# Layer 1's first convolution on two float32r parts of the features instead of three bf16 parts

### What does this kernel compute?

```python
def _gcn_conv(x, W, b, src, dst, n):
    xw = x @ W
    deg = jax.ops.segment_sum(jnp.ones(src.shape[0], x.dtype), dst, num_segments=n)
    dinv = jnp.where(deg > 0, jax.lax.rsqrt(deg), 0.0)
    norm = dinv[src] * dinv[dst]
    agg = jax.ops.segment_sum(xw[src] * norm[:, None], dst, num_segments=n)
    return agg + b
...
x = jax.nn.relu(_gcn_conv(event_emb, W1, b1, src, dst, n))
```

### What was edited?

`Yp` becomes two float32r parts (`split2`), and each block is one matmul of 512 float32r columns. A matmul takes both operands in float32r, so ScalarE copies each adjacency tile from bf16 into one of two float32r buffers; an adjacency buffer is free for the next load once it is widened, no longer once it is multiplied. TensorE waits for VectorE's sums of two tiles back on every tile (before, on the first tile of each four, for those of the tile just before). VectorE adds two parts and Y. The queries QT are freed ahead of `gcn`, which makes room for the wide buffers.

```diff
+def split2(dve, nc, whole, parts):
+    nc.vector.tensor_copy(parts[0], whole)
+    dve.drain()
+    return nc.vector.tensor_tensor(parts[1], whole, parts[0], ALU.subtract)
...
-                split3(dve, nc, K.Y[:, tiles, 0:y_width], y_rest[:],
-                       [K.Yp[:, tiles, i * y_width:(i + 1) * y_width] for i in range(3)])
+                if y_scale is None:
+                    split3(dve, nc, K.Y[:, tiles, 0:y_width], y_rest[:],
+                           [K.Yp[:, tiles, i * y_width:(i + 1) * y_width] for i in range(3)])
+                else:
+                    split2(dve, nc, K.Y[:, tiles, 0:y_width],
+                           [K.Yp[:, tiles, i * y_width:(i + 1) * y_width] for i in range(2)])
...
+        wide = [m.sb(f"wide{i}", (ROWS, TILES * ROWS), F32R) for i in range(2)]
...
-            load_tiles(sp, adj, K.adj, arrived, done)
+            load_tiles(sp, adj, K.adj, arrived, widened)
+
+        @block.scalar
+        def _(act):
+            def tile(t, c, j):
+                act.wait_ge(arrived[c], (j + 1) * 32 + START)
+                act.wait_ge(done, t - 1 + 2)
+                nc.scalar.activation(wide[c % 2][:], adj[c][:], ACT.Copy).then_inc(widened, 1)
+            four_by_four(act, tile)
...
-                pe.wait_ge(arrived[c], (j + 1) * 32 + START)
-                pe.wait_ge(used, (t if c == 0 else t - 1) + START)
+                pe.wait_ge(widened, t + 1 + START)
+                pe.wait_ge(used, t - 1 + 2)
                 for s in range(TILES):
-                    w = adj[c][:, s * ROWS:(s + 1) * ROWS]
-                    nc.tensor.matmul(ps_a[b][0:ROWS, :], w, K.Yp[:, s, 0:512], start=(s == 0), stop=(s == TILES - 1))
-                    last = nc.tensor.matmul(ps_b[b][0:ROWS, 0:C], w, K.Yp[:, s, 512:768],
+                    last = nc.tensor.matmul(ps[b][0:ROWS, :], wide[b][:, s * ROWS:(s + 1) * ROWS], K.Yp[:, s, :],
                                             start=(s == 0), stop=(s == TILES - 1))
                 last.then_inc(done, 1)
...
-                nc.vector.tensor_tensor(acc[:], ps_a[b][0:ROWS, 0:C], K.Y[:, t, :], ALU.add)
-                dve.drain()
-                nc.vector.tensor_tensor(acc[:], acc[:], ps_a[b][0:ROWS, C:2 * C], ALU.add)
-                dve.drain()
-                nc.vector.tensor_tensor(acc[:], acc[:], ps_b[b][0:ROWS, 0:C], ALU.add).then_inc(used, 1)
+                nc.vector.tensor_tensor(acc[:], ps[b][0:ROWS, 0:C], K.Y[:, t, :], ALU.add)
+                dve.drain()
+                nc.vector.tensor_tensor(acc[:], acc[:], ps[b][0:ROWS, C:2 * C], ALU.add).then_inc(used, 1)
```

More of the change, by code:

```diff
@@ L17 @@
 F32 = mybir.dt.float32
+F32R = mybir.dt.float32r
 BF16 = mybir.dt.bfloat16
@@ L231, in front @@
         e_q, r_q = m.sb("e_q", (128, KC, GROWS)), m.sb("r_q", (128, KC, GROWS))
-        y_rest = m.sb("y_rest", (ROWS, GROUP, y_width))
+        y_rest = m.sb("y_rest", (ROWS, GROUP, y_width)) if y_scale is None else None
         ps_t = [m.ps(f"ps_t{i}") for i in range(3)]
@@ L2156, in gcn @@
         adj = [m.sb(f"adj{i}", (ROWS, TILES * ROWS), BF16) for i in range(4)]
+        wide = [m.sb(f"wide{i}", (ROWS, TILES * ROWS), F32R) for i in range(2)]
         bias = m.sb("bias", (ROWS, C))
         acc = m.sb("acc", (ROWS, C))
-        ps_a = [m.ps(f"ps_a{i}") for i in range(2)]
-        ps_b = [m.ps(f"ps_b{i}") for i in range(2)]
+        ps = [m.ps(f"ps{i}") for i in range(2)]
         arrived = [m.sem(f"in{i}") for i in range(4)]
-        b_in, done, used = m.sem("b_in"), m.sem("done"), m.sem("used")
+        b_in, widened = m.sem("b_in"), m.sem("widened")
+        done, used = m.sem("done", start=2), m.sem("used", start=2)
         block = m.block()
@@ L2188, in tile @@
             def tile(t, b, i):
-                dve.wait_ge(done, t + 1 + START)
-                nc.vector.tensor_tensor(acc[:], ps_a[b][0:ROWS, 0:C], K.Y[:, t, :], ALU.add)
+                dve.wait_ge(done, t + 1 + 2)
+                nc.vector.tensor_tensor(acc[:], ps[b][0:ROWS, 0:C], K.Y[:, t, :], ALU.add)
                 dve.drain()
-                nc.vector.tensor_tensor(acc[:], acc[:], ps_a[b][0:ROWS, C:2 * C], ALU.add)
-                dve.drain()
-                nc.vector.tensor_tensor(acc[:], acc[:], ps_b[b][0:ROWS, 0:C], ALU.add).then_inc(used, 1)
+                nc.vector.tensor_tensor(acc[:], acc[:], ps[b][0:ROWS, C:2 * C], ALU.add).then_inc(used, 1)
                 dve.drain()
@@ L2552, in program @@
             with ExitStack() as early:
[L2553 to L2557, removed]
+                K.Yp = sb(early, "Yp1", (ROWS, TILES, 2 * C), F32R)
+                with ExitStack() as queries:
+                    K.QT = sb(queries, "QT1", (128, KC, NODES))
+                    degree_scale(nc, K)
+                    front(nc, K, "front1", D["L1_gnn_W1"], C, D["L1_mix_Wkv"], D["L1_mix_Wq"], K.DINV)
+                    mix_tail_l1(nc, K, D)
                 gcn(nc, K, D)
```

### What did one profiled run look like?

The page is one execution under the profiler, slowest core; times in us unless marked ns, Lnnn a source line. Parts: engine busy times, 40 slices in busy tenths (PEclk is TensorE's granted clock), DMA queues, the critical chain, the costliest instruction groups (busy, mean ns, idle before and its releaser), DMA issues. The chain is left out here.

```text
span 2618.3 us, 43317 instructions
## 1 busy us (share of the span) xinstructions
PE 2080.0 (79%) x12672; PEld 1675.2 (64%) x12672; DVE 1548.4 (59%) x4199; ACT 953.1 (36%) x1814; POOL 410.4 (16%) x478
## 2 busy tenths in 40 slices
PE   7758888688862469993697799759999966999992
PEld 4436666556431358882465577548888855999992
DVE  3489999688347852222576122259999756444443
ACT  4425555355010216662341000036666531333330
POOL 0000000366100014441000000000000001333330
PEclk9979999788875559996798899889999955999996
DMA  2023333300720421224000433202211071522115
GB/s 62 10 80 119 119 119 119 108 1 1 190 73 22 130 62 63 66 64 105 26 0 6 109 84 95 68 14 60 60 56 52 12 229 44 176 71 71 48 43 157
DMA packets 90753, 196.32 MB, mean 75 GB/s; under 512 B 13993, under 2 KB 56484, under 8 KB 90670
## 3 DMA queue, kind: packets, MB, share of 16 engines
q1 hardware_dynamic: 75880, 160.70, 21.6%
q0 software_dynamic: 11520, 31.47, 3.9%
q10 hardware_dynamic: 3270, 3.20, 0.4%
HBM read 130.94 MB, written 64.39 MB: 75 GB/s over the span
## 5 line engine op out<-in xcount | busy, mean ns | idle before, releaser
L1849 PEld LDWEIGHTS experts_ps_h<-experts_xt,experts_up 128*128 128x128 f32 x2944 | 346.1, 193 | 28.1 <-issue 24.8
L1849 PE MATMUL experts_ps_h<-experts_xt,experts_up 128*128 128x128 f32 x2944 | 355.4, 278 | 4.4 <-ACT experts_xt L1883 1.7
L2498 PE MATMUL gat_ps_o<-Y,gat_prob_t 125*125 125x256 f32 x1250 | 273.9, 379 | 0.0
L1940 DVE COPY experts_up<-up 128x1024 f32 (+1 forms) x184 | 122.0, 693 | 243.7 <-ACT experts_hid L1893 167.2
L2498 PEld LDWEIGHTS gat_ps_o<-Y,gat_prob_t 125*125 125x125 f32 x1250 | 232.7, 188 | 33.8
L1150 PE MATMUL adj_ps_w<-adj_one_k,adj_one_s 128*125 128x500 bf16 x1000 | 178.9, 305 | 80.3 <-DVE adj_one_k L1081 57.8
L1861 PE MATMUL experts_ps_o<-experts_down,experts_hid 128*128 128x256 f32 x960 | 226.8, 379 | 0.3 <-ACT experts_hid L1893 0.3
L2178 PE MATMUL gcn_ps_a<-Yp,gcn_adj 125*125 125x512 bf16 x625 | 206.1, 383 | 20.9 <-DMA gcn_adj<-adjacency 11.0
L1908 ACT ACTIVATE experts_down<-down 128x1024 f32 (+1 forms) x120 | 138.8, 1157 | 138.7 <-DVE experts_out L1957 76.1
L1861 PEld LDWEIGHTS experts_ps_o<-experts_down,experts_hid 128*128 128x128 f32 x960 | 173.1, 190 | 19.3 <-issue 0.5
L1150 PEld LDWEIGHTS adj_ps_w<-adj_one_k,adj_one_s 128*125 128x125 bf16 x1000 | 98.6, 138 | 130.6 <-DVE adj_one_k L1081 58.2
(11 more groups left out here) (357 smaller groups left out, 3869.9 us busy)
## 6 DMA issues: line engine op xcount, KB each, us to landing
adjacency<-adj_tile SPq DMA_DIRECT2D x25, 683.6 KB
adjacency_t<-adj_tile_t SPq DMA_DIRECT2D x25, 683.6 KB
adj_in<-adjacency_t SPq DMA_DIRECT2D x25, 683.6 KB
gcn_adj<-adjacency SPq DMA_DIRECT2D x25, 683.6 KB
cnt<-adjacency_t SPq DMA_DIRECT2D x25, 683.6 KB
up<-in_L_ffn_w SPq DMA_DIRECT2D x32, 512.0 KB, 4.8
combine_got<-pair SPq DMA_DIRECT2D x20, 560.0 KB
down<-in_L_ffn_w SPq DMA_DIRECT2D x16, 512.0 KB, 6.7
```

The lines of the kernel that those rows point to most:

```text
L1849: last = nc.tensor.matmul(ps[:, h * 128:(h + 1) * 128], w[:, k * H + h * 128:k * H + (h + 1) * 128], xt[b][:, k, :], start=(k == 0), stop= ...
L1940: last = nc.vector.tensor_copy(ups[r % 2][n][:], X.ups[n][:, bass.ds(place, 1), :].rearrange("p e w -> p (e w)"))
L2498: last = nc.tensor.matmul(ps_o[b][0:ROWS, 0:C], prob_t[:, s * ROWS:(s + 1) * ROWS], K.Y[:, s, :], start=(s == 0), stop=(s == TILES - 1))
```

### How fast was the old version?

| what | value |
|---|---|
| time, median of 3 runs | 2624.94 us |
| span of the profiled execution | 2618.3 us |
| TensorE matmuls busy (PE) | 2080.0 us, 79% |
| VectorE busy (DVE) | 1548.4 us, 59% |
| ScalarE busy (ACT) | 953.1 us, 36% |
| moved by DMA | 196.32 MB, mean 75 GB/s |

### What was expected?

The prediction took TensorE to set the convolution's time. Its terms, -67 (matmuls), -10 (wait), +3 (first widening) and -1 (layer 1's front), sum to -75 us, from 2625 to 2550 us, range 2537 to 2590.

### Did it help?

Run time went down by 2.6%.

The changed kernel takes 2555.86 us, the median of 4 runs (2551.44 to 2560.8), against 2623.08 us (2620.17 to 2625.05) for the kernel before in 4 runs, three of which are those of its first table. The ratio is 0.974, 95% interval 0.972 to 0.976: 67.2 us faster.

What follows compares the result with a forecast made beforehand.

Steps and rivals of the forecast that it cites:

- matmuls, 768 to 512 columns: Convolution: 625 pairs of matmuls making 200 us become 625 single matmuls of 512 columns making 133 us, 67 us less.
- wait for VectorE's sums: Convolution: TensorE's 9.9 us of waiting ahead of the first tile of each group of four goes.
- the first widening shows: Convolution: ScalarE widens a tile in some 2.9 us, under TensorE's 5.3, so only the first copy adds time, +3 us.
- layer 1's front: Layer 1's front: VectorE loses two passes per group while TensorE is busy 73.5 of 75 us; 1 us less at most.
- A product that isn't split goes at the bf16 rate, 0.213 us for 512 columns: Convolution: an unsplit float32r matmul of 512 columns takes 0.213 us, so 625 make 133 us, 67 us less.
- Weight loads of 4 bytes stay hidden: Convolution: the f32 weight loads, 188 ns each, should stay hidden behind the matmuls.
- The relaxed wait is worth 9.9 us: Convolution: TensorE waits only for sums of two tiles back, so its 9.9 us of waiting goes.
- ScalarE's copy and the loads stay behind TensorE: Convolution: widening takes 2.9 us against TensorE's 5.3 a tile; loads need 147 GB/s, under 195, so DMA stays hidden.
- VectorE's shorter split in the front is off the path: Layer 1's front: VectorE loses two passes per group where TensorE is busy 73.5 of 75 us; 1 us at most.
- The other side, two cycles for a 4-byte column: Convolution: 512 columns cost 438 ns, matmuls 274 us instead of 200, kernel near 2690 us; slower by over 0.2%: 0.10.

### Why was the prediction right, and which term was off?

The forecast was 75 us less, 2550 us, in a range of 2537 to 2590; the changed kernel took 2555.86 us, 67.2 us less than before.

The main cause, outright: TensorE sets the length of this convolution, and the change cuts the moving columns of each of its 625 block products from 768 to 512, in a type whose product is one matmul record here, at 1.08 times the distance of a bf16 one. That takes the 25 tiles, by their steady pace, from 8.125 us each to 5.833 us, 57.3 of the 65.8 us by which the stage shrank. With the changed structure kept and only the type put back to bf16 (which drops low bits of the features) a tile took 5.395 us: the columns are the gain, and float32r gives a little of it back.

| term | forecast | measured in the traces |
|---|---|---|
| matmuls, 768 to 512 columns | -67 us | -57.3 us (25 x (8.125 - 5.833)) |
| wait for VectorE's sums | -10 us | -10.9 us (6 x 1.82) |
| the first widening shows | +3 us | +2.9 us (first matmul 12.1 instead of 9.2 us after the first issue) |
| layer 1's front | -1 us | -0.9 us |
| sum | -75 us | -66.2 us |

The runs' medians differ by 67.2 us, 1 us more than this sum. That the time came within 6 us of the forecast, with a sum that is 8.8 us short of it, is in part luck: the kernel before took 2623.08 us in the 4 runs compared, 1.9 us less than the figure that the forecast started from.

- **A product that isn't split goes at the bf16 rate, 0.213 us for 512 columns.** This is the term that was mis-sized, -67 us where the traces show -57.3. That such a product isn't split was right: the trace shows one record for each matmul, and nothing like the 438 ns that two cycles a column would take. But a matmul took 233.3 ns. In bf16, in the same place, it took 215.8. The type costs 17.5 ns, 10.9 us over 625 matmuls. With 384 columns a float32r matmul took 175.4 ns, so the cost is by the column: 0.452 ns against 0.416 in bf16. The rest is rounding. A bf16 matmul of 512 columns took 215.8 ns and not 213, 1.7 us more over the stage; and the pair of 512 and 256 columns of before was put at 0.32 us where 8.125 us for 25 pairs says 0.325, so the columns of before were worth 203 us and not 200, which worked the other way.
- **Weight loads of 4 bytes stay hidden.** Right: with 64 instead of 125 stationary columns in 23 of the 25 matmuls of a tile a load took 135 instead of 189 ns, and the tile 0.04 us less.
- **The relaxed wait is worth 9.9 us.** Right in the stage: made alone in the kernel before, it shortened the convolution from 230.2 to 219.0 us. Between the medians of whole runs it was 5.2 us (interval 2 to 10), less certain than the stage, whose start wanders by up to 7 us from one profile to the next.
- **ScalarE's copy and the loads stay behind TensorE.** Right: the copy took 2.82 us in a tile of 5.83, TensorE idled once only (ahead of the first tile), and the loads ran at 120 GB/s over the stage, at 231 where they had several buffers to fill. The Trainium skill, page "ScalarE: Activation LUTs", section "What ACT_TABLE_LOAD costs", gives 186 ns and 0.833 ns an element for an activation with immediate scale and bias. By it 3125 elements are estimated at 2.79 us, and the trace, at 2.82, agrees.
- **VectorE's shorter split in the front is off the path.** Right: 14.5 us less busy time, 0.9 us less front.
- **The other side, two cycles for a 4-byte column.** It didn't come. It was read from plain f32 matmuls elsewhere in the kernel before (1250 records for 625 products of 256 columns, 273.9 us busy). Their records of 219 ns come in twos and together cost four times a bf16 product; that fits two partial products in each record, and then they don't say what an unsplit 4-byte product costs. The 0.452 ns a column measured in float32r does. The Trainium skill, page "FP8 and Floating Point Precision", section "TensorE Precision Notes", describes a true FP32 product as four passes and reduced-precision FP32 as 4-byte values cut down to 22 bits. The trace agrees with the first: 438 ns for 256 columns is 4.0 times the 109.2 ns of bf16. What a product keeps of its bits, no run here shows.

What stays open is why a float32r column takes 0.452 ns at a granted clock of 1.00, 9% more than in bf16. It is not ScalarE's copy and not the loads, and at most 2 ns of the 17.5 are the length of the weight load. The runs changed the type of both operands together, so they don't say which of the two brings it; whether the reading of 4-byte operands or something in the array sets it, no run here tells. One trait shows in the traces: the cost isn't even. From tile 4 on, the starts of float32r matmuls lie 225 to 255 ns apart, in the last tile too, where ScalarE and the DMA engines are idle, and those of bf16 matmuls in the same loop 215 or 216 ns. So 0.452 ns is a mean over many matmuls.

### What carries over to other kernels?

Where a product with an exact small-integer operand is TensorE-bound, count moving columns: two float32r parts instead of three bf16 parts cut a block from 325 to 233 ns here, and the widening of the other operand cost only the 2.9 us ahead of the first tile, because ScalarE was idle and faster (2.8 us a tile) than TensorE (5.8). Price float32r at some 0.45 ns a column, not at the bf16 rate. And a wait that is uneven over an unrolled loop (here every fourth tile, for the sums just before it) is worth a semaphore that starts higher: two lines, and 11 us of the stage in the trace.

### What did the runs show of the hardware?

- float32r matmul, 125 x 125 weights, at a granted clock of 1.00: 233.3 ns for 512 columns and 175.4 for 384 from start to start in the mean, one record each; bf16: 215.8 for 512. The single distances of 512 columns lie between 225 and 255 ns in float32r, and are 215 or 216 in bf16. The Trainium skill, page "TensorE: Matmul & The Clock Gate", section "Wait — 56ns, not 53.3ns?", gives 215.7 ns as the distance of warm matmuls of 512 columns; by that figure the bf16 run agrees to 0.1 ns, and the float32r one is 17.6 ns above it.
- The record of a 4-byte weight load of 125 columns took 185 ns (the median; 189 in the mean) against 137 in bf16. Cutting it to 135 ns moved the distance of 512-column matmuls by 2 ns.
- The last tile's first sum on VectorE begins 0.42 to 0.43 us after the start of the tile's last matmul, against 0.52 to 0.56 us for the tiles in the loop, in float32r and in bf16 alike; the matmuls themselves keep their distance. A cadence read from the sums is 0.12 us short in the last tile.
